# A transformer layer with 2:4-sparse feed-forwards: the order of maxima, scores and masks

**Trace summary.** One profiled execution on the slowest core, in us unless ns is written; L12 is line 12 of the kernel. 1 busy time (PEld: TensorE's weight loads), 2 busy tenths in 40 slices (PEclk: granted clock), 3 DMA queues, 4 the chain that ended last, 5 costly groups with the idle time before them and its releaser, 6 DMA issues.

```text
span 404.2 us, 5426 instructions; the slowest of 8 cores (402.9 to 404.2 us)
## 1 busy us (share of the span) xinstructions
PE 387.5 (96%) x2118; PEld 290.1 (72%) x2118; DVE 228.0 (56%) x335; ACT 169.3 (42%) x228; POOL 183.0 (45%) x143
## 2 busy tenths in 40 slices
PE   7899999999999989899999998999999999999996
PEld 6688788888888868574434432789878888888884
DVE  4711955935634987757565716651194683653493
ACT  1744173272164144254356576344527327114211
POOL 3558069175065363517284243224907827404032
PEclk9999999999999999989999999999999999999999
DMA  8846117246034000110114130000621613100002
GB/s 220 256 158 204 54 52 202 59 122 191 2 104 157 0 0 2 42 38 0 54 66 119 54 102 5 0 0 17 218 79 55 204 54 137 72 2 0 2 0 104
DMA packets 10553, 32.41 MB, mean 80 GB/s; under 512 B 1432, under 2 KB 1816, under 8 KB 10528
## 3 DMA queue, kind: packets, MB, share of 16 engines
q1 hardware_dynamic: 10528, 32.07, 25.4%
HBM read 29.43 MB, written 1.05 MB: 75 GB/s over the span
## 4 chain that ended last, share of the span: by engine, by line
PE 74%; DVE 16%; ACT 5%; DMA 2%; issue 2%; POOL 1%; SPq 1%; DVEq 0%; POOLq 0%
PE banks L988 37%; PE banks L996 14%; PE banks L1050 5%; PE banks L1112 4%; PE banks L1192 3%; PE banks L1175 3%; DMA stage<-weights 2%; PE banks L1064 2%; PE banks L1059 2%; DVE first L797 2%; DVE top L798 1%; DVE neg_max L898 1%; DVE mag L800 1%; DVE keep L819 1%; DVE h L826 1%
## 5 line engine op out<-in xcount | busy, mean ns | idle before, releaser
L576 POOL TENSOR_TENSOR w<-stage,w 128x1024 fp32r<-128x1024 f32 x26 | 64.8, 2518 | 47.6 <-ACT w L650 47.6
L988 PE MATMUL banks<-xt_hi,w 128*128 128x512 f32 (+1 forms) x304 | 83.6, 358 | 2.5 <-POOL w L576 1.5
L988 PE MATMUL banks<-xt_hi,wb 128*128 128x512 f32 x256 | 80.0, 390 | 0.9 <-DVE h L839 0.9
L839 DVE TENSOR_TENSOR h<-h,banks 128x512 f32<-128x512 f32 x32 | 21.9, 686 | 97.5 <-ACT h L683 97.5
L683 ACT ACTIVATE h<-banks 128x512 f32<-128x512 f32 x32 | 19.1, 597 | 118.1 <-PE banks L988 118.1
L988 PEld LDWEIGHTS banks<-xt_hi,w 128*128 128x128 f32 x304 | 54.3, 189 | 12.1 <-DVE xt_lo L781 3.4
L988 PEld LDWEIGHTS banks<-xt_hi,wb 128*128 128x128 f32 x256 | 48.1, 188 | 11.7 <-DVE h L839 1.7
L988 PE MATMUL banks<-xt_lo,w 128*128 128x512 f32 (+1 forms) x152 | 54.0, 355 | 0.0
L898 DVE TENSOR_REDUCE neg_max<-banks 128x2 f32<-128x1024 f32 x32 | 38.8, 1219 | 22.3 <-PE banks L1050 22.3
L988 PE MATMUL banks<-xt_lo,wb 128*128 128x512 f32 x128 | 49.8, 389 | 0.0
L576 POOL TENSOR_TENSOR odd<-stage,odd 128x1024 fp32r<-128x1024 f32 x8 | 21.4, 2700 | 58.9 <-ACT odd L650 58.9
(11 more groups left out here) (122 smaller groups left out, 535.4 us busy)
## 6 DMA issues: line engine op xcount, KB each, us to landing
stage<-weights SPq DMA_DIRECT2D x53, 512.0 KB, 4.2
wb<-wb SPq DMA_DIRECT2D x24, 64.0 KB, 2.0
residual<-tokens SPq DMA_DIRECT2D x4, 256.0 KB, 3.5
out<-residual SPq DMA_DIRECT2D x3, 256.0 KB, 2.1
cos<-cosines SPq DMA_DIRECT2D x1, 256.0 KB, 9.1
sin<-sines SPq DMA_DIRECT2D x1, 256.0 KB, 9.9
out<-residual SPq DMA_DIRECT2D x2, 128.0 KB, 1.8
ident<-identity SPq DMA_DIRECT2D x1, 64.0 KB, 4.9
```

The lines of the kernel that those rows point to most:

```text
L576: pool.tensor_tensor(piece_home(n, 1), stage[:, n % SLOTS, :], piece_home(n, 0).bitcast(FP32), ALU.subtract).then_inc(w_lo_by_pool, 1)
L839: dve.tensor_tensor(h[u % 2][:, r, :], h[u % 2][:, r, :], gu[:, r % 2, 1, :], ALU.mult).then_inc(h_done, 1)
L988: last = nc.tensor.matmul(gu[:, r % 2, kind, at], w[a][:, k, r, :], xt[b][:, k, at], start=k == 0 and n == 0, stop=k == KC - 1 and n == 2)
```

**Old kernel.**

- time before, median of 3 runs: 406.3 us (406.2 to 406.32)
- profiled execution, its own time: 405.99 us
- span of its slowest core: 404.2 us
- TensorE matmul busy: 387.5 us, 96% of the span
- VectorE busy: 228.0 us, 56%
- ScalarE busy: 169.3 us, 42%
- GpSimd busy: 183.0 us, 45%
- share of TensorE in the chain that ended last: 74%
- granted clock of the 8 cores: 0.992 to 1.000

**Computes.**

```python
x = x + 0.5 * ffn(layernorm(x), w_gate, w_up, w_down)
x = x + attn(layernorm(x), W_q, W_k, W_v, W_o)
x = x + 0.5 * ffn(layernorm(x), w_gate, w_up, w_down)

def ffn(x):        # 512 -> 2048 -> 512
    h = silu(x @ w_gate) * (x @ w_up)
    # of every 4 neighbours of h the 2 largest by magnitude are kept, the others become 0
    return sparsify_2to4(h) @ w_down

def attn(x):       # 16 query heads, 4 key/value heads, head width 32
    Q, K, V = x @ W_q, x @ W_k, x @ W_v
    Q, K = rope(Q), rope(K)              # K and V are shared by 4 query heads each
    return softmax(Q @ K.T / sqrt(32)) @ V @ W_o     # heads joined before W_o
```

**Patch.** Four things are done. In both feed-forwards, the multiplication of block 1's first tile goes ahead of the last operation of block 0's masks, and in the last block the comparisons within the first pair of tiles are made over all tokens right after the third tile, so that each half's `compare` has one pair left. In attention's opening list, max 5 stands alone, each of max 6 to 9 stands in front of scores 0 to 3 (before, max 5 to 9 stood in front of scores 0 to 4), scores 4 stands alone, and the split of the second group of queries is ahead of the first "max_split". In the last group, one more scores step stands ahead of its first "value", and the split of group 2's outputs comes one unit later. Where a max stands beside scores, its first pass is issued before the waits for the rows and the splits.

```diff
@@ -183,6 +183,7 @@
         h_done = sem("h_done")
         mag_done = sem("mag_done")
         mask_step = sem("mask_step")
+        first_pair_step = sem("first_pair_step")
         masked = sem("masked")
         hs_hi_done = sem("hs_hi_done")
         hs_lo_done = sem("hs_lo_done")
@@ -399,10 +400,10 @@
                        ("project", 1), ("split", 0), ("rotate", 1), ("project", 2), ("split", 1), ("rotate", 2),
                        ("project", 3), ("split", 2), ("rotate", 3), ("project", 4), ("split", 3),
                        ("max", 0), ("rotate", 4), ("max", 1), ("v", 0), ("max", 2), ("max", 3), ("v_turn", 0),
-                       ("max_split", 0), ("max", 4), ("max_turn", 0),
-                       ("max", 5), ("scores", 0), ("subtract", 0), ("split", 4), ("max", 6),
-                       ("scores", 1), ("subtract", 1), ("max", 7), ("scores", 2), ("subtract", 2), ("max_split", 1),
-                       ("max", 8), ("scores", 3), ("subtract", 3), ("max_turn", 1), ("project", 5), ("max", 9),
+                       ("split", 4), ("max_split", 0), ("max", 4), ("max_turn", 0),
+                       ("max", 5), ("max", 6), ("scores", 0), ("subtract", 0), ("max", 7),
+                       ("scores", 1), ("subtract", 1), ("max_split", 1), ("max", 8), ("scores", 2), ("subtract", 2),
+                       ("max_turn", 1), ("max", 9), ("scores", 3), ("subtract", 3), ("project", 5),
                        ("scores", 4), ("rotate", 5), ("subtract", 4))
 
         LAST_STEPS = (("out", 0), ("add_out", 0), ("out", 1), ("add_out", 1), ("out_early", 2), ("out", 2),
@@ -456,12 +457,14 @@
                     add_scores()
                     if splits:
                         found.append(("max_turn", g + 2))
+                    if j == ADDED_FROM:
+                        add_scores()
                     found.append(("value", j))
                     add_scores()
                     found.append(("sum", j))
                     if kt == TILES - 1 and g < CHUNKS - 1:
                         found.append(("normalise", g))
-                if kt == 0 and g > 0:
+                if kt == (1 if g == CHUNKS - 1 else 0) and g > 0:
                     found.append(("o_split", g - 1))
                 if j == 0:
                     found.append(("split", 5))
@@ -787,17 +790,28 @@
                 for at in stored_parts(t) if f == 1 else (slice(0, H),):
                     dve.scalar_tensor_tensor(x[:, t, at], y[:, t, at], 0.5, x[:, t, at], ALU.mult, ALU.add).then_inc(x_added, 1)
 
+            def compare_first_pair(f):
+
+                dve.wait_ge(mag_done, 2 * (f * (BLOCKS + 1) + LAST) + parts(LAST))
+                dve.tensor_tensor(first[:, 0, :], mag[:, 0, :], mag[:, 1, :], ALU.is_ge).then_inc(first_pair_step, 1)
+                dve.tensor_tensor(top[:, 0, :], mag[:, 0, :], mag[:, 1, :], ALU.max).then_inc(first_pair_step, 1)
+                dve.wait_ge(first_pair_step, 3 * f + 2)
+                dve.tensor_tensor(mag[:, 0, :], mag[:, 0, :], mag[:, 1, :], ALU.min).then_inc(first_pair_step, 1)
+
             def compare(f, u, part):
 
 
                 at = part_columns(u, part)
-                even, odd = mag[:, 0:R:2, at], mag[:, 1:R:2, at]
+                pairs = slice(1, 2) if u == LAST else slice(0, 2)
+                even, odd = mag[:, 2 * pairs.start:R:2, at], mag[:, 2 * pairs.start + 1:R:2, at]
                 before = MASK_STEPS * part_index(f, u, part)
                 dve.wait_ge(mag_done, 2 * (f * (BLOCKS + 1) + u) + (3 + part if parts(u) == 2 else 2))
-                dve.tensor_tensor(first[:, :, at], even, odd, ALU.is_ge).then_inc(mask_step, 1)
-                dve.tensor_tensor(top[:, :, at], even, odd, ALU.max).then_inc(mask_step, 1)
+                dve.tensor_tensor(first[:, pairs, at], even, odd, ALU.is_ge).then_inc(mask_step, 1)
+                dve.tensor_tensor(top[:, pairs, at], even, odd, ALU.max).then_inc(mask_step, 1)
                 dve.wait_ge(mask_step, before + 2)
                 dve.tensor_tensor(even, even, odd, ALU.min).then_inc(mask_step, 1)
+                if u == LAST:
+                    dve.wait_ge(first_pair_step, 3 * f + 3)
                 dve.wait_ge(mask_step, before + 3)
                 dve.tensor_tensor(both[:, 0, at], mag[:, 0, at], top[:, 1, at], ALU.is_ge).then_inc(mask_step, 1)
                 dve.tensor_tensor(both[:, 1, at], mag[:, 2, at], top[:, 0, at], ALU.is_gt).then_inc(mask_step, 1)
@@ -814,6 +828,9 @@
                 dve.tensor_tensor(keep[:, 0:R:2, at], first[:, :, at], split[:, :, at], ALU.mult).then_inc(mask_step, 1)
                 dve.wait_ge(mask_step, before + 8)
                 dve.tensor_tensor(keep[:, 1:R:2, at], split[:, :, at], keep[:, 0:R:2, at], ALU.subtract).then_inc(mask_step, 1)
+                if (u, part) == (0, 0):
+
+                    gated(f, 1, 0)
                 dve.wait_ge(mask_step, before + 9)
                 pairs = keep[:, :, at].rearrange("p (a e) n -> p a e n", e=2)
                 dve.tensor_tensor(pairs, pairs, both[:, :, at].unsqueeze(2).broadcast_to((P, 2, 2, width)),
@@ -845,11 +862,10 @@
                             gated(f, u, r)
                         if r == 1 and u > 0:
                             masked_low(f, u - 1, 0)
+                        if (u, r) == (LAST, 2):
+                            compare_first_pair(f)
                     compare(f, u, 0)
                     choose(f, u, 0)
-                    if u == 0:
-
-                        gated(f, 1, 0)
                     apply(f, u, 0)
                 compare(f, LAST, 1)
                 masked_low(f, LAST, 0)
@@ -1140,12 +1156,12 @@
                     beside = BESIDE.get(index)
                     if beside is not None:
                         wait_max(beside)
+                    if beside is not None:
+                        max_products(beside, 0)
                     wait_rows(pe, g, pair)
                     wait_split(pe, EARLY - 1 + g)
                     if index == 0:
                         pe.wait_ge(constants_set, 5)
-                    if beside is not None:
-                        max_products(beside, 0)
                     wait_pair_free(pe, pair_of(step, index))
                     for n in range(len(PASSES)):
                         if beside is not None and n + 1 < len(PASSES):
```

**Forecast.** TensorE, busy for 96% of the span, was taken as the bound, so only its waits could be gained. Feed-forwards, last group and opening summed as 406.3 - 2.2 - 1.4 + 0.7 = 403.4 us, range 402.3 to 405.2 us.

**Outcome.** New time over old: 1.0185, so slower.

The changed kernel takes 413.54 us (median of 6 runs, 412.38 to 415.37) where the kernel before takes 406.3 us. The ratio is 1.0185, 95% interval 1.0156 to 1.0214: slower by about 7.2 us, where 2.9 us less was forecast. Some executions fall into a slower state of the chip, one die at a granted clock down to 0.82; all ratios here leave them out, so that of the kernel with the earlier up multiplication alone rests on two executions.

What follows compares the result with a forecast made beforehand.

Steps and rivals of the forecast that it cites:

- The first feed-forward term: Feed-forwards: TensorE's two waits for the up multiplication, 0.9 us, go, as it passes ahead of a longer mask operation.
- The way to slower: Opening loses about 2.5 us, feed-forward waits only move on, last group returns 1 us: 407.8 us; slower by over 0.2%: 0.08.
- The other feed-forward term: Feed-forwards: TensorE's two waits for low parts of the last masked half, 1.3 us, go through moved and halved comparisons.
- The opening: Attention's opening: two steps' worth more TensorE work, 1.6 us, against a 0.94 us gap filled; net loss about 0.7 us.
- The last group: Attention's last group: TensorE nearly without a gap, three waits for exponentials take 2.0 us; gain about 1.4 us.

Runs made afterwards that it cites:

- the opening with the late split: Kernel before with the new opening list alone, but the second query group's split put back behind the first subtract: 412.92 us against 406.81, ratio 1.0158.

**Why the prediction was wrong.**

It forecast 403.4 us; 413.54 us was measured, 1.0185 times the time before.

**The main cause.** In both feed-forwards the earlier up multiplication saved TensorE's short wait in block 1, and by that alone brought GpSimd's next two weight subtractions 0.76 us closer to the start of VectorE's four masking multiplications of block 1 (1.07 us behind it in place of 1.83, in the second feed-forward 1.05 in place of 1.81). The multiplications did not move along, since VectorE's masks of block 1 keep time with GpSimd: their first two operations are held up by GpSimd's four earlier weight subtractions, and these follow block 0's masks, not TensorE's wait (GpSimd's run of subtractions begins 4.2 us after the start of block 0's masking multiplications in the kernels before and after). On all 8 cores of the eight kernels traced here the four multiplications begin 17.37 to 17.44 us after the first of those four subtractions in 126 of 128 feed-forwards (17.54 and 17.56 in the other two), while ScalarE's magnitudes, from which the masks start, came anywhere from 4.25 to 5.93 us after it in those 126. So the weight copy in ScalarE's queue, behind which the magnitudes wait, does not set this time.

Two of the four multiplications were then held up by the next subtractions, the four took 6.87 us in place of 2.50, the next up multiplication was late, TensorE waited 2.7 us for it and ran at a granted clock down to 0.50 for some microseconds afterwards. The stretch is 3.8 and 3.7 us longer in the two feed-forwards, together 7.5 us; the span grew by 7.3 us, so all else together came to -0.2 (2.4 us more up to the end of the opening, 0.5 and 1.0 us less behind it, and 1.1 us less from first weights that happened to come sooner). With this part of the change undone and the rest kept, the time goes back to 406.71 us (ratio 1.0009); with this part alone, the ratio is 1.0161; and with the whole change kept and GpSimd's two subtractions made to wait for the multiplications, the kernel takes 405.79 us (0.9993).

**The first feed-forward term, a gain of 0.9 us: the step that failed.** The prediction said that "the first wait goes, since the multiplication passes ahead of a mask operation longer than the wait". In block 1 it went. But the prediction treated a TensorE that arrives sooner as a gain to be added to the sum, and did not follow what the earlier arrival starts: silu, ScalarE's weight copies, then GpSimd's subtractions, on top of a VectorE stage that is not earlier. The gain was there, 0.76 us in each feed-forward, until the meeting took 4.6 us (block 2's first silu 1.87 us sooner than in the kernel before, the down products behind it 2.72 us later). The way to slower that the prediction named let the waits "move to the next producer" and gave them no growth; the wait came back six times as long (2.67 us for 0.44), in the next block.

**The other feed-forward term, a gain of 1.3 us: right in mechanism.** The waits for the low parts of the last masked half, one in each feed-forward, fell from 1.3 to 0.2 us in total, and the end of the second feed-forward is 1.0 us shorter, 0.6 us of it this wait.

**The opening, a net loss of 0.7 us: mis-sized, 2.5 us when its list is put into the kernel before alone (1.0061).** What was missed is that the early split of the second query group on GpSimd meets VectorE's split of the first maxima: a VectorE operation of 0.17 us took 1.16, TensorE's wait for it 1.7 us in place of 0.7, and in the kernel with the list alone the granted clock was at 0.50 from 172 to 178 us, in the kernel before from 174 to 176. With GpSimd's query split held behind VectorE's maxima split the opening takes 0.8 us more than before in the trace, and the kernel 1.0028 times the time. That this is near the 0.7 us forecast for the steps that no longer run side by side is in part luck: that opening ran at a granted clock of 1.00, while in the kernel before it was 0.66 and 0.50 from 172 to 176 us. By these two figures the opening before lost up to 1.7 us to the clock (an estimate: 0.34 and 0.50 of 2 us each), so at one and the same clock the new list may cost up to 2.5 us.

**The last group, a gain of 1.4 us: 0.5 us from the end of the opening to the end of this group.** Its two waits for exponentials, 1.6 us, are gone, but the sums then waited 1.2 us for VectorE's adding of exponentials, whose second addition ran beside GpSimd's scaling of outputs (3.45 us for two, where the next two took 2.35). The prediction had TensorE nearly without a gap there. That this meeting is the cause there was not tried by a run.

The signs could have been read before the change. One operation of VectorE's masks (L798) took 1.22 us in block 0, at 42.23; in block 1 of the kernel before, beside GpSimd's four subtractions, which end at 70.35, it and the one ahead of it took (timeline of the kernel before):

```profile
59.88 10.47 POOL L576 TENSOR_TENSOR w<-stage,w 128x1024 fp32r<-128x1024 f32 x4
...
66.00 2.10 DVE L797 TENSOR_TENSOR first<-mag 128x1024 bf16<-128x1024 f32 x1 [3.50 <-ACT mag L673]
...
68.02 3.42 DVE L798 TENSOR_TENSOR top<-mag 128x1024 f32<-128x1024 f32 x1
...
71.47 1.22 DVE L800 TENSOR_TENSOR mag<-mag 128x1024 f32<-128x1024 f32 x1
```

So VectorE's masks were already tied to GpSimd there. And their later passing was a narrow one: VectorE's fourth masking multiplication began at 79.11, GpSimd's next subtraction at 79.12. On one core of the kernel with the new opening list alone, whose feed-forwards are unchanged, GpSimd came 1.65 us behind the first multiplication in place of 1.83 in the first feed-forward: the fourth took 2.89 us and the four 4.70.

The Trainium skill, page "SBUF — State Buffer", section "SBUF: two separate sides", states the rule behind these hold-ups: a VectorE operation with two SBUF inputs and a GpSimd operation that reads SBUF need the same port pair, which is an exclusive lock, and whichever starts first has it for its whole instruction while the other blocks. This case's traces agree: the same multiplication took 0.68 us, or 2.89 us where a subtraction was under way.

**What to carry to other kernels.**

When a wait of the busiest engine is taken away, everything that it starts comes sooner by that much, and everything that keeps time with something else does not: before adding up gains, list the pairs of operations on VectorE and GpSimd that just miss each other in the trace, and see how large the gap between them is. Here 0.76 us turned a passing, by 0.01 us, into a meeting that cost some 3.8 us net in each feed-forward, for a wait of 0.44 us that was saved. A wait on the engine that has time, here GpSimd, can fix such an order: the kernel with it took 405.79 us against 406.46 of the kernel before, and its order no longer hangs on so small a gap.

**What the runs showed of the hardware.**

- The hold-up comes by the instruction: two GpSimd subtractions (5.25 us together) lengthened exactly two of four VectorE multiplications, from 0.68 to 2.85 and 2.89 us, 4.4 us in all. GpSimd pays as well: in the kernel before, the subtraction that began 0.01 us behind a VectorE multiplication took 2.93 us, the next one 2.40. The up multiplication, which reads one input from PSUM, took 0.68 us right beside a subtraction (kernel before, at 79.71). A VectorE operation of 8 elements a partition paid 1 us for meeting a subtraction of 1.26 us.
- In the middle of the program, each TensorE wait of 1.67 to 2.69 us on the slowest core of a trace was followed by a granted clock at or near 0.50 for 2 to 8 us: after 2.67 us in the feed-forward 48 products took 12.80 us, and after 1.74 us in the opening with the late split the clock stayed at 0.50 from 178 to 186 us, where the opening took 26.1 us (163.84 to 189.90) against 20.7 us without that wait. The first wait cost 4.6 us with the slow products behind it, the second 5.4 us.
- Elsewhere it was not so regular. A wait of 1.85 us at 9.40 us, in the kernel with the new opening list alone, was followed by a granted clock of 1.00 up to 16 us. The waits of 0.69 and 0.94 us in the opening were followed by 0.66 and 0.50 in the kernel before (172 to 176 us), and by no lower clock in the kernel with the earlier up multiplication alone.
